# Shorter first steps of the node stages, transposes between the products, index columns kept from the start, and four empty tiles left out

### What is the reference?

```python
x = _layernorm(x + _L0_gnn_ref(x, edge_index, edge_weight, W, b))        # weighted sum over edges of (x @ W.T + b)[src]
x = _layernorm(x + _L1_gnn_ref(x, edge_weight1, edge_index, ...))        # sum over edges of relu([x_row, x_col, dist] @ W_msg + b_msg)
x = _layernorm(x + _L2_gnn_ref(x, edge_index, Wq, bq, Wk, bk, Wv, bv, Wr, br))   # attention, softmax over a node's edges
x = _layernorm(x + _L3_gnn_ref(x, weight, bias, src, dst, edge_type_4))  # maximum over edges of one of 4 products
return x
```

### What was edited?

Node stages have 15 steps, of 2, 5 and then 13 times 7 blocks. In the node stages of the second and third layer TensorE does four products of a step, then the next step's transposes, and then the last three products. The weights of a node stage are loaded after the first rows instead of ahead of them, and waited for only where they are used. The row numbers of the first two groups are loaded once, in the prologue, into a tile that stays (`first_ix`); the third node stage turns them into the row numbers of the fourth edge stage. The pipelines over quads leave out the last quad (four tiles), which holds no edges.

```diff
+SIZES = [2, STEP - 2] + [STEP] * (STEPS - 1)
+BEGIN = [sum(SIZES[:n]) for n in range(len(SIZES) + 1)]
+QUADS_IN_ALL = -(-E // QE)
...
-    for s in range(-max(lead for _, lead in stages), STEPS):
+    for s in range(-max(lead for _, lead in stages), len(SIZES)):
...
-            if isinstance(k, int) and not 0 <= k <= last:
+            if isinstance(k, int) and not (0 <= k <= last and body * k + at < QUADS_IN_ALL):
...
+            sp.dma_start(keep.first_ix[:, :, :], a["src_pt"][:, 0:2 * TILES].rearrange("p (g t) -> p g t", t=TILES).bitcast(U32)).then_inc(ix_in, 16)
+            sp.wait_ge(ix_in, 16)
...
-            if cat:
-                sp.dma_start(w[:, :], a[f"w{layer}"][:, 0:cat]).then_inc(weights_in, 16)
-                sp.dma_start(bias[:, :], a[f"b{layer}"][0:cat].rearrange("(o c) -> o c", o=1).broadcast_to([P, cat])).then_inc(weights_in, 16)
             if layer == 2:
-                sp.dma_start(wupd[:, :], a["w_upd"]).then_inc(weights_in, 16)
+                sp.dma_start(wupd[:, :], a["w_upd"]).then_inc(upd_in, 16)
+
+            def load_weights(n, h, k):
+                if cat and n == 0:
+                    sp.dma_start(w[:, :], a[f"w{layer}"][:, 0:cat]).then_inc(weights_in, 16)
+                    sp.dma_start(bias[:, :], ...).then_inc(weights_in, 16)
...
-            in_steps(sp, [(load, 4)] + ...)
+            in_steps(sp, [(load, 4), (load_weights, 4)] + ...)
...
-            if n_weights:
-                pe.wait_ge(weights_in, 16 * n_weights)
-            if own is not None:
-                pe.wait_ge(own_added, 1)
+            if layer == 2:
+                pe.wait_ge(upd_in, 16)
...
-            in_steps(pe, ([(multiply, 0), (turn, 1)] if cat else []) + ([(aggregate, 3)] if acc is not None else []))
+            def multiply(first, end):
+                def multiply_some(n, h, k):
+                    if first == 0:
+                        if n == 0:
+                            pe.wait_ge(weights_in, 16 * 2)
+                            if own is not None:
+                                pe.wait_ge(own_added, 1)
+                        pe.wait_ge(xT_made, made(n))
+                    for b in range(first, min(end, SIZES[n])):
+                        ...
+            in_steps(pe, ([(multiply(0, STEP), 0), (turn, 1)] if layer == 1 else [(multiply(0, 4), 0), (turn, 1), (multiply(4, STEP), 0)] if cat else []) + ([(aggregate, 3)] if acc is not None else []))
...
+            if layer == 3:
+                v.wait_ge(types_in, 16)
+                v.scalar_tensor_tensor(keep.first_ix[:, :, :], keep.first_ix[:, :, :], float(RELS), first_types[:, :, :], ALU.mult, ALU.add)
...
     def load_indices(self, sp, of, n, h, k):
+        if isinstance(n, int) and n < 2:
+            return
...
+            ix = self.first_ix if isinstance(n, int) and n < 2 else self.ix
```

More of the change, by code:

```diff
@@ L144, in by_step, with rows_of_step, blocks_two_steps_ago, quads_through @@
     return flat.rearrange("(b p) f -> p b f", p=P)[:, n * STEP:(n + 1) * STEP, :]
+def rows_of_step(flat, n):
+    return flat.rearrange("(b p) f -> p b f", p=P)[:, BEGIN[n]:BEGIN[n + 1], :]
+def blocks_two_steps_ago(n):
+    return sum(SIZES[n % 2:n:2])
+def quads_through(n):
+    return min(QUADS * n + QUADS, QUADS_IN_ALL) if isinstance(n, int) else QUADS * n + QUADS
 def row_to_all(row, n):
@@ L739, in scatter @@
                     pool_wait(pool, xh_made, made(n))
-                for b in range(STEP):
-                    e = n * STEP + b
+                for b in range(SIZES[n]):
+                    e = BEGIN[n] + b
                     if cat:
@@ L762, in aggregate @@
                     pe.wait_ge(in_landed[h], landed(k, 1))
-                for b in range(STEP):
-                    e, ps = n * STEP + b, agg_ps[n % agg_bufs][:, b * P:(b + 1) * P]
+                for b in range(SIZES[n]):
+                    e, ps = BEGIN[n] + b, agg_ps[n % agg_bufs][:, b * P:(b + 1) * P]
                     if layer == 2:
@@ L778, in turn @@
                     pe.wait_ge(xT_made, made(n - 1))
-                for b in range(STEP):
+                for b in range(SIZES[n]):
                     mm = pe.transpose(tr_ps[:, b * P:(b + 1) * P], xh[:, h, b, :], keep.ident[:, :])
                 mm.then_inc(tr_made, 1)
[L783 to L789, removed]
-            in_steps(pe, ([(multiply, 0), (turn, 1)] if cat else []) + ([(aggregate, 3)] if acc is not None else []))
+            def multiply(first, end):
[7 more added lines that the diff above has]
+                    for b in range(first, min(end, SIZES[n])):
+                        e = BEGIN[n] + b
+                        if e >= slots:
+                            pe.wait_ge(mm_used, e - slots + 1)
+                        turned = tab[:, e, :] if layer == 2 else xT[:, h, b * P:(b + 1) * P]
+                        pe.matmul(slot_of(n, b)[:, 0:cat], turned, w[:, :], start=True, stop=True).then_inc(mm_made, 1)
+                return multiply_some
+            in_steps(pe, ([(multiply(0, STEP), 0), (turn, 1)] if layer == 1 else [(multiply(0, 4), 0), (turn, 1), (multiply(4, STEP), 0)] if cat else []) + ([(aggregate, 3)] if acc is not None else []))
         @block.scalar
@@ L798, in root @@
                     act.wait_ge(shift_made, free(n))
-                act.activation(dev[:, h, :], mv[:, h, :, 1], ACT.Sqrt, bias=keep.eps[:, :]).then_inc(dev_made, 1)
+                act.activation(dev[:, h, 0:SIZES[n]], mv[:, h, 0:SIZES[n], 1], ACT.Sqrt, bias=keep.eps[:, :]).then_inc(dev_made, 1)
             def copy_turned(n, h, k):
@@ L803, in copy_turned @@
                 if n >= 2 and layer != 2:
-                    act.wait_ge(mm_made, STEP * free(n))
+                    act.wait_ge(mm_made, BEGIN[free(n)])
                     if layer == 3:
                         act.wait_ge(out_landed[h], landed_before(k, 1))
-                turned = tab[:, n * STEP:(n + 1) * STEP, :].rearrange("p b f -> p (b f)") if layer == 2 else xT[:, h, :]
-                act.copy(turned, tr_ps[:, 0:STEP * P]).then_inc(xT_made, 1)
+                turned = tab[:, BEGIN[n]:BEGIN[n + 1], :].rearrange("p b f -> p (b f)") if layer == 2 else xT[:, h, 0:SIZES[n] * P]
+                act.copy(turned, tr_ps[:, 0:SIZES[n] * P]).then_inc(xT_made, 1)
             def scaled(n, h, k):
@@ L815, in scaled @@
                     else:
-                        act.wait_ge(to_landed[h], landed_before(k, STEP))
-                for b in range(STEP):
+                        act.wait_ge(to_landed[h], 16 * blocks_two_steps_ago(n))
+                for b in range(SIZES[n]):
                     rows = act.activation(xh[:, h, b, :], xin[0][:, h, b, :], ACT.Identity, scale=inv[:, h, b:b + 1], bias=shift[:, h, b:b + 1])
@@ L824, in _, with weights_ready @@
         def _(v):
[L825 to L829, removed]
+            def weights_ready(n, h, k):
+                if cat and n == 0:
+                    v.wait_ge(weights_in, 16 * 2)
+                    if own is not None:
+                        v.tensor_tensor(w[:, own:own + D], w[:, own:own + D], keep.ident[:, :], ALU.add).then_inc(own_added, 1)
             done = 0
@@ L839, in sums @@
             def sums(n, h, k):
+                size = SIZES[n]
                 if layer != 4:
                     v.wait_ge(in_landed[h], landed(k, loads))
-                y = xin[0][:, h, :, :]
+                y = xin[0][:, h, 0:size, :]
                 if layer == 1:
                     for other in xin[1:]:
-                        after(v.tensor_tensor(y, y, other[:, h, :, :], ALU.add))
+                        after(v.tensor_tensor(y, y, other[:, h, 0:size, :], ALU.add))
                 else:
                     v.wait_ge(agg_made, made(n))
-                    agg = agg_ps[n % agg_bufs][:, 0:STEP * P].rearrange("p (b f) -> p b f", f=D)
-                    z = xin[-1][:, h, :, :]
+                    agg = agg_ps[n % agg_bufs][:, 0:size * P].rearrange("p (b f) -> p b f", f=D)
+                    z = xin[-1][:, h, 0:size, :]
                     if layer == 2:
@@ L853, in sums @@
                     if layer == 3:
[L854 to L856 removed]
+                        shares, whole = ratio[:, 0:size * P], rest[:, 0:size * HEADS]
+                        after(v.tensor_scalar(whole, agg_ps[n % agg_bufs][:, STEP * P:STEP * P + size * HEADS], 1.0, None, ALU.max))
+                        after(v.reciprocal(whole, whole))
+                        v.tensor_tensor(shares.rearrange("p (s c) -> p s c", c=HC), agg_ps[n % agg_bufs][:, 0:size * P].rearrange("p (s c) -> p s c", c=HC), whole.unsqueeze(2).broadcast_to([P, size * HEADS, HC]), ALU.mult).then_inc(agg_used, 1)
                         v.wait_ge(agg_used, made(n))
[L858 removed]
+                        after(v.tensor_tensor(z, z, shares.rearrange("p (b f) -> p b f", f=D), ALU.add))
                     if layer == 4:
@@ L861, in sums @@
                             v.wait_ge(xh_made, free(n))
```

(42 more changed lines are left out.)

48 lines of the change are left out of this document (27 added, 21 removed).

### What does the profiler show before the change?

How to read it: one execution, slowest core, us unless ns; L and a number is a source line. 1 busy time by engine, 2 the same in 40 slices (tenths; PEclk the granted TensorE clock), 3 DMA queues, 4 the chain that set the end, 5 groups by cost and what they waited for, 6 DMA issues and landing times. The chain is left out here.

```text
span 9926.8 us, 189622 instructions
## 1 busy us (share of the span) xinstructions
PE 6881.1 (69%) x45014; PEld 6003.6 (60%) x45014; DVE 4873.8 (49%) x10288; ACT 3495.2 (35%) x12077; POOL 7388.8 (74%) x6766
## 2 busy tenths in 40 slices
PE   5655555555553599999998788888888555555554
PEld 3544444444443288888887588888886455555554
DVE  4544444444443633333333677777777533333333
ACT  3222222222221244444444355555554233333332
POOL 4588888888888577777776677777775777777776
PEclk9877777777776799999999989999898777777776
DMA  6344444444444844444444566666665422223222
GB/s 194 46 53 55 53 55 53 53 55 53 55 53 47 250 136 133 133 132 132 133 132 131 174 185 185 184 184 187 183 184 179 139 79 81 79 80 81 79 81 75
DMA packets 1011914, 1131.16 MB, mean 114 GB/s; under 512 B 308267, under 2 KB 749806, under 8 KB 1011506
## 3 DMA queue, kind: packets, MB, share of 16 engines
q0 software_dynamic: 426496, 584.88, 30.4%
q1 hardware_dynamic: 585304, 544.97, 18.2%
HBM read 814.19 MB, written 321.46 MB: 114 GB/s over the span
## 5 line engine op out<-in xcount | busy, mean ns | idle before, releaser
L510 POOL DMA_INDIRECT acc<-edge_sums,edge_ix x1568 | 2418.8, 1543 | 597.1 <-issue 285.9
L933 POOL DMA_INDIRECT edge_rows<-kv,edge_ix x1568 | 1499.9, 957 | 505.0 <-issue 450.6
L933 POOL DMA_INDIRECT edge_rows<-types,edge_ix x1568 | 1489.4, 950 | 491.4 <-issue 466.3
L933 POOL DMA_INDIRECT edge_rows<-a,edge_ix x1568 | 1479.6, 944 | 500.5 <-issue 465.2
L564 PE MATMUL edge_sum_psum<-edge_weighted,edge_equal 128*128 128x128 f32 x3136 | 514.7, 317 | 1334.0 <-ACT edge_weighted L580 1334.0
L564 PEld LDWEIGHTS edge_sum_psum<-edge_weighted,edge_equal 128*128 128x128 f32 x3136 | 468.2, 229 | 1349.3 <-issue 1349.3
L1077 DVE TENSOR_TENSOR edge_spread<-edge_rel,edge_place_psum 128x512 f32<-128x512 bf16 x784 | 503.4, 683 | 1217.4 <-PE edge_msg_psum L1021 1200.2
L553 PE MATMUL edge_row_psum<-edge_tab,edge_spread 128*128 x6272 | 929.5, 309 | 0.0
L553 PEld LDWEIGHTS edge_row_psum<-edge_tab,edge_spread 128*128 128x128 f32 x6272 | 851.7, 218 | 109.5 <-issue 109.5
L1150 PE MATMUL edge_in_psum<-keep_ident,edge_rows 128*128 128x128 f32 x1568 | 333.3, 349 | 835.2 <-DMA edge_rows<-types,edge_ix 831.2
L1348 PE MATMUL edge_q_psum<-rows_tab,edge_spread 128*128 x6272 | 876.8, 299 | 46.5 <-issue 43.2
(11 more groups left out here) (209 smaller groups left out, 13727.2 us busy)
## 6 DMA issues: line engine op xcount, KB each, us to landing
edge_rel<-rel SPq DMA_DIRECT2D x196, 512.0 KB
hot<-edge_hot SPq DMA_DIRECT2D x392, 256.0 KB
edge_hot<-hot SPq DMA_DIRECT2D x392, 256.0 KB
edge_rel<-rel SPq DMA_DIRECT2D x392, 128.0 KB
edge_far<-far SPq DMA_DIRECT2D x98, 512.0 KB
acc<-edge_sums,edge_ix POOLq DMA_INDIRECT x1568
node_in<-acc SPq DMA_DIRECT2D x56, 448.0 KB
edge_rows<-a,edge_ix POOLq DMA_INDIRECT x1568
```

The costliest lines, as they stand in the source:

```text
L510: pool.indirect_dma_start(out=t[f"acc{e % ACCS}"][:, :], out_offset=bass.IndirectOffsetOnAxis(ap=ix[:, h, e:e + 1], axis=0), in_=sums[:, h ...
L933: pool.indirect_dma_start(out=self.rows[:, h, e, :], out_offset=None, in_=table[:, :], in_offset=bass.IndirectOffsetOnAxis(ap=self.ix[:, h ...
```

### How long did it take before?

| what | value |
|---|---|
| time, median of 3 | 9929.91 us (9927.86 to 9932.69) |
| the profiled execution's own time | 9928.52 us |
| span of its trace | 9926.8 us |
| mean granted TensorE clock, as a share of full speed | 0.837 |
| TensorE matmuls busy | 6881.1 us (69%) |
| VectorE busy | 4873.8 us (49%) |
| ScalarE busy | 3495.2 us (35%) |
| GpSimd busy | 7388.8 us (74%) |
| first edge stage's scatters, L510 | 1568 |
| gathers of the other three edge stages, L933 | 1568 each |

### Did it help?

The kernel now needs 0.62% less time.

| | before | changed |
|---|---|---|
| time, median | 9930.51 us (4 runs, 9927.86 to 9932.69) | 9868.14 us (4 runs, 9867.64 to 9869.43) |
| ratio to before, 95% interval | | 0.9938 (0.992 to 0.9955) |
| span of the trace | 9926.8 us | 9866.7 us |
| mean granted TensorE clock | 0.837 | 0.837 |

The kernel became 62 us faster. The page of the changed kernel, its costliest groups, answers to the earlier trace rows: four transfers fewer in each edge stage, at the same length each (32 gathers of each stage stand in a group of their own now, since they read `first_ix`).

A forecast was written before the change was run, and what follows sets the result against it. GpSimd's indirect DMAs were taken to pace the edge stages, and a product-transpose-copy chain the second node stage. Savings of 23 + 4 + 11 + 3 + 10 + 20 = 71 us gave about 9860 us, range 9838 to 9885 us.

The forecast's parts named there:

- two terms: 4 us from one quad fewer in the attention stage's drain; 11 us from an index wait gone in the second edge stage.
- a third: Four node stages: a first step of two blocks and no TensorE wait for the bias, 5 us each, 20 us.
- the quad: Edge stages: one quad left out saves GpSimd 7.7 us in the first and 5.1 us in each gathering one, 23 us.
- the fourth edge stage: Fourth edge stage: starts 3 us earlier, without load and index arithmetic.
- the attention stage drains its last group after its last gather: End of the third edge stage (attention): one quad fewer to drain should save some 4 us more.
- The largest miss: Second edge stage's start: kept indices remove a 9.2 us wait and start 2 to 3 us earlier, 11 us, if TensorE catches up.
- Transposes between the products: Second node stage: a shorter product, transposes, copy, product chain saves about 1 us a step, 10 us; third node stage nothing.
- Short first steps and late weights: All four node stages: pipelines fill sooner and TensorE no longer waits for the third's bias; 5 us each, 20 us.

### Why was the prediction nearly right in its sum and wrong in two of its terms?

The forecast was 9860 us, 71 us less than before; 9868.1 us was measured, 62 us less. The direction and the range held, but two terms failed outright (15 us forecast, none of it measured) and a third gave 7 us too little. That the sum is only 9 us off is in part luck: the quad and the fourth edge stage gave 5 us more than forecast, and some 8 us lie in stages and stretches that no term named.

The main cause is the quad without edges that every edge stage leaves out. With this quad alone put back the kernel took 9897.1 us against 9868.1 us, and read by stage it costs 24 to 27 us: 8.5, 4.6, 2.9 and 4.9 us of GpSimd's transfers, and 2.3 us and 1 to 4 us in the drains of the second and fourth edge stage. The forecast had 23 us for the transfers, by 7.7 us in the first stage and 5.1 us in each of the others, and that was right. It missed that the empty quad's rows, all one and the same row of the table, arrive late: in the fourth edge stage 5.0 us after the start of the quad's last gather, where 2.6 us is the median.

The forecast added 4 us because the attention stage drains its last group after its last gather, and a quad less would be a quad less to drain. This step was wrong. TensorE runs six quads behind the gathers, so eight reductions follow the last gather with or without that quad, and the drain measured 27.6 us before, 30.5 us after and 29.3 us with the quad put back. The 2.9 us between before and after go with TensorE's granted clock in the drain: 1.00 before (2.4 GHz, the higher of its two levels), and 0.53, close to the lower level (1.2 GHz), for 5 us of the drain after, when TensorE had been busy for 7.3 of the 10 us before; over all traces the drain took 26.9 to 28.2 us at a mean clock of 0.97 to 1.00 and 28.9 to 30.5 us below that.

The largest miss is the second edge stage. The forecast took away a wait of 9.2 us for the second index tile and 2 to 3 us ahead of the first one, 11 us, on the condition that TensorE can catch up. The first gather did come 1.4 us sooner after the last scatter, and the 9.2 us wait went; but GpSimd then ran through its 32 gathers and stood still for 12.45 us, for the index tile of the third group. That load stands in SyncE's order behind the stores of four quads, and these quads start only when TensorE has its table and the small loads behind it: its first quad starts 31 us after GpSimd's first gather, and the kept indices change nothing in that. With the indices of the first two groups loaded in the stages again the stage took the same 1976.4 us. TensorE was not the limit: with that load issued two quads sooner the wait shrank from 12.45 to 5.28 us and the stage's gathers from 1964.7 to 1957.5 us. The step that failed is the assumption that the wait seen is the last one; the next wait in the same queue took its place.

In the fourth edge stage the forecast gave 3 us for starting without load and index arithmetic. It was 5.7 us: 2.6 us from the earlier start, and the rest because GpSimd gets three more gathers out before one of them is held up until VectorE's memset is over, for 7.55 us instead of 10.82 us. For the attention stage nothing was expected, and nothing came that stands clear of the spread: its first gather came 4.2 us sooner, but the stage took 1993.5 to 1997.7 us with kept indices and 1995.2 us without.

Transposes between the products were to give 10 us in the second node stage and nothing in the third, where VectorE is busy 9.28 of 10 us. With the transposes put behind all products again the steady part of the second stage took 7.6 us more and that of the third 4.3 us more, with steps of 10.2 and 9.9 us instead of 9.4 us; the third stage fills 2.1 us faster that way, so the order is worth about 10 us in all. The mechanism was right; the split was not, since an engine busy 93% of the time still waited each step. The step did not reach the 8.8 us that GpSimd needs for seven blocks where nothing else holds it, because the next products now wait behind the aggregation in TensorE's order (1.44 us of VectorE's wait in each step).

Short first steps and late weights were to give 5 us in each node stage. The fillings shrank by 1.9, 4.8, 2.6 and 4.1 us, 13.4 us instead of 20. Here the reason was sized wrongly for the short steps: with seven blocks in every step again only the fourth stage lost clearly (3.8 us), and the third filled 2.1 us faster. That is the same 2.1 us as with the old order of transposes, so it seems to come of the two parts together, which was not tried. Weights loaded ahead of the first rows cost 2.6 and 2.7 us in the second and third. The first scatter comes up to 12 us sooner, but after two blocks GpSimd waits for the next step, and by the eighth scatter most of it is gone.

What stays open: the terms do not add up exactly. They give about 25 us for the quad, 10 for the order, 5 for the weights, 6 for the indices, 2 to 7 for the short steps and 3 in the first two node stages, where either of two parts is enough, some 51 to 56 of 60 us; the rest lies within what untouched stages differ from trace to trace. Except for the quad, no part's share can be told from the whole times, only from its stage. Nor was it tried whether the repeated row is what makes the empty quad's rows late, or what the second edge stage would gain with the index load ahead of all stores.

### What carries over to other kernels?

Before counting the removal of a wait as gain, follow the waiting engine through its queue to the next thing that it will need, and see what that stands behind: kept indices for two groups only moved the wait to the third. Measure a shorter first step where the pipeline has handled the same amount of work, here the eighth scatter, and not at the first output. Work on padding can be dearer than its share, and how much of it a drain holds is set by the lag between engines and not by the number of quads in all.

### What did the runs show of the hardware?

One indirect DMA of GpSimd that is issued while VectorE clears 128 x 12672 floats can be held until about 1 us after the memset's end: 10.82 us in the kernel before and with the indices loaded in the stages, 8.80 us with the transposes behind all products, 7.55 us in the changed kernel, instead of 0.94 us. It is not the first one issued during the memset in the changed kernel, but the fourth. In the second edge stage a memset of the same shape and length (10.62 us at 3431.45 us in the kernel before) held none of the gathers beside it, which went on at 0.94 us. The Trainium skill, page "SBUF — State Buffer", section "Who interferes with whom", says that a VectorE instruction with at most one SBUF input, outside its two-port modes, does not contend with GpSimd; the second edge stage agrees with it, the fourth does not, and no run here tells the two apart.

GpSimd's indirect gathers followed each other every 1.25 us (0.94 us and 0.30 us of issue) in all edge stages behind the first, whether they fetched 512 or 1024 bytes a row. The Trainium skill, page "DMA: Bandwidth & Descriptors", section "Specifications", gives about 1 us as first-byte latency of this path. No row here shows that latency by itself: 0.94 us is how long one gather keeps GpSimd, and the rows of a quad were read 2.6 us (median, fourth edge stage) after the start of its last gather.

Gathers whose indices name one row landed later here; that the repeated row is the cause was not tried by itself. In the fourth edge stage the rows of the quad with 512 equal indices were read 5.0 and 5.4 us after the start of its last gather in the two traces that have it, those of a quad with 192 equal ones after 3.6 to 3.7 us, and in the second edge stage the DMA engines were 88% busy for it against 39% for about the same bytes in the changed kernel.

A load of 512 KB issued on SyncE right behind one of 6272 KB held SyncE for 23.3 to 23.7 us in all eight traces; the same load took 0.33 to 0.44 us later in the stage.
